# Three layer norms taken by row tiles, the second tile's last sums in a bank of their own, and three unread products dropped

## The edit

Norms 0, 3 and 4 are taken tile by tile: add, statistics, Ln and Exp, scaling and transpose of a tile no longer wait for the other tile. In norms 3 and 4 the last sums are issued tile 0 first; those of tile 1 go to another bank (2 or 0) and are added to `Y` afterwards, so that VectorE may read bank 6 before they end. At norm 0 the order of TensorE, ScalarE and VectorE around the last self-attention units changes, one key transpose goes between the two tiles' transposes, and two go behind the first query products. At norm 3 one of the key products goes behind the transposes. Three matmuls whose result nobody reads, issued while norm 4 runs, are dropped.

```diff
-    late = [("kt0", i) for i in range(2, 7)] + [("q0", 0), ("kt0", 7)] + [("q0", i) for i in range(1, NP)]
+    late = [("kt0", i) for i in range(2, 6)] + [("q0", 0), ("kt0", 6), ("q0", 1), ("kt0", 7)] + [("q0", i) for i in range(2, NP)]
...
+BY_TILE = (0, 3, 4, 5)
+NORMS = [sum(NT if n in BY_TILE else 1 for n in range(L)) for L in range(6)]
...
+        Y3p, Y4p = ps[:, 2, 0:D], ps[:, 0, 0:D]
...
-            def transposes(L):
+            def transposes(L, between=None):
                 for t in range(NT):
+                    if t == 1 and between:
+                        between()
                     pe.wait_ge(ln_done, NT * (L - 1) + t + 1)
...
+            def weigh4_last():
+                for t in range(NT):
+                    for u in (2, 3):
+                        pe.wait_ge(U4.pt_ready, u + 1)
+                        for q in range(2):
+                            for j in range(2):
+                                rows = slice(64 * j, 64 * j + 64)
+                                last = mm((Yp[rows, 0, :], Y4p[rows])[t], PTx[:, u % 2, q, t, j * T:(j + 1) * T], VO[:, 2 * u + q, 2 * t + j, :],
+                                          start=t == 1 and u == 2 and q == 0, stop=u == 3 and q == 1, skip_group_check=True)
+                    last.then_inc((y4_done, y_done)[t], 1)
...
             turn0(3)
+            cross_keysT0(0)
+            weigh0_self(3)
             project0_self(2)
-            weigh0_self(3)
-            for i in range(2):
-                cross_keysT0(i)
+            cross_keysT0(1)
             project0_self(3)
-            for i in range(2, 6):
+            for i in range(2, 4):
                 cross_keysT0(i)
...
-            transposes(1)
-            cross_keysT0(6)
+            transposes(1, lambda: cross_keysT0(4))
+            cross_keysT0(5)
...
-                if i == 0:
-                    cross_keysT0(7)
+                if i < 2:
+                    cross_keysT0(6 + i)
... in project (norm 3's sums)
+                if u == NU - 1:
+                    for t in range(NT):
+                        for half in range(KD):
+                            last = mm((Yp[:, 0, :], Y3p)[t], VT[:, u % 2, half * CN + t * P:half * CN + (t + 1) * P],
+                                      wo_w[:, KD * u + half, :], start=t == 1 and half == 0, stop=half == KD - 1, skip_group_check=True)
+                        last.then_inc((y3_done, y_done)[t], 1)
+                    return
...
-            for i in range(1, 4):
+            for i in range(1, 3):
                 keys1(i)
             transposes(4)
+            keys1(3)
...
-            weigh_pairs(U4, 4, NU - 1)
-            for _ in range(3):
-                mm(bank(0), ident, VO[:, 0, 0:2, :].rearrange("p b n -> p (b n)"), start=True, stop=True)
+            weigh4_last()
             transposes(5)
... ScalarE
+            def ln_tile(L, n, t):
+                act.wait_ge(ln_var, NORMS[L] + n + 1)
+                act_(std[:, t:t + 1], mv[:, t, 1:2], ACT.Ln, bias=eps5).then_inc(ln_log, 1)
+                act.wait_ge(ln_log, NORMS[L] + n + 1)
+                act_(rstd[:, t:t + 1], std[:, t:t + 1], ACT.Exp, scale=-0.5).then_inc(ln_std, 1)
...
-            for i in (0, 1, 2, 4):
+            ln_tile(0, 0, 0)
+            for i in (0, 1, 2):
                 turned_keys(i)
-            ln_rstd(0)
+            ln_tile(0, 1, 1)
+            turned_keys(4)
             xt_copy(1)
... VectorE
+            def last_tile_apart(L, done, apart):
+                v.wait_ge(done, 1)
+                order.then(tt(Y[:, 0, :], Yp[:, 0, :], X[:, 0, :], ALU.add))
+                partly = order.count(tt(Y[:, 1, :], Yp[:, 1, :], X[:, 1, :], ALU.add))
+                tile_stats(0)
+                if L == 4:
+                    tile_norm(L, 0, 0)
+                v.wait_ge(y_done, L + 1)
+                v.wait_ge(v_own, partly)
+                tt(Y[:, 1, :], apart, Y[:, 1, :], ALU.add).then_inc(y_read, 1)
+                v.wait_ge(y_read, L + 2)
+                tile_stats(1)
+                if L == 3:
+                    tile_norm(L, 0, 0)
+                tile_norm(L, 1, 1)
...
             weighed0(2)
+            v.wait_ge(d_x, 16)
+            tt(Y[:, 0, :], Yp[:, 0, :], X[:, 0, :], ALU.add).then_inc(y0_read, 1)
+            v.wait_ge(y0_read, 1)
+            tile_stats(0)
             weighed0(3)
+            tile_norm(0, 0, 0)
...
-            layer_norm(0, beside=lambda: turned_keys(3))
+            v.wait_ge(y_done, 1)
+            tt(Y[:, 1, :], Yp[:, 1, :], X[:, 1, :], ALU.add).then_inc(y_read, 1)
+            v.wait_ge(y_read, 2)
+            tile_stats(1)
+            tile_norm(0, 1, 1)
+            turned_keys(3)
             turned_keys(5)
-            turned_keys(6)
...
-            layer_norm(3, beside=second_keys)
+            last_tile_apart(3, y3_done, Y3p)
+            second_keys()
```

More of the change, by code:

```diff
@@ L243, in build @@
         step_mm, step_free = sem("step_mm"), {b: sem(f"step_free{b}") for b in (0, 1, 3, 4, 5, 7)}
-        y_sum = sem("y_sum")
+        y_sum, y0_read = sem("y_sum"), sem("y0_read")
+        y3_done, y4_done = sem("y3_done"), sem("y4_done")
         xt_psum, xt_ready = sem("xt_psum"), sem("xt_ready")
@@ L601, in project0, with weigh4 @@
                 last.then_inc(y_done if u == NU - 1 else U1.o_done, 1)
-            def weigh_pairs(U, L, u):
-                pe.wait_ge(U.pt_ready, u + 1)
+            def weigh4(u):
+                pe.wait_ge(U4.pt_ready, u + 1)
                 if u == 0:
-                    pe.wait_ge(y_read, L + 1)
+                    pe.wait_ge(y_read, 5)
                 for q in range(2):
@@ L611, in weigh_pairs @@
                             last = mm(ps[64 * j:64 * j + 64, 6, t * D:(t + 1) * D], PTx[:, u % 2, q, t, j * T:(j + 1) * T],
-                                      VO[:, 2 * u + q, 2 * t + j, :], start=u == 0 and q == 0 and t == 0, stop=u == NU - 1 and q == 1,
+                                      VO[:, 2 * u + q, 2 * t + j, :], start=u == 0 and q == 0 and t == 0, stop=u == 1 and q == 1 and t == 1,
                                       skip_group_check=True)
-                last.then_inc(y_done if u == NU - 1 else U.o_done, 1)
+                last.then_inc(U4.o_done, 1)
+            def weigh4_last():
+                for t in range(NT):
+                    for u in (2, 3):
+                        pe.wait_ge(U4.pt_ready, u + 1)
+                        for q in range(2):
[4 more added lines that the diff above has]
+                    last.then_inc((y4_done, y_done)[t], 1)
             pe.wait_ge(d_first, 16)
@@ L670, in weigh0_self @@
                 pe.wait_ge(U0.pt_ready, u + 1)
+                if u == 3:
+                    pe.wait_ge(U0.ot_v, 3)
                 for m in range(4):
@@ L681, in project0_self @@
                     pe.wait_ge(d_a0o, 16)
+                if u == 2:
+                    pe.wait_ge(y0_read, 1)
                 last = mm(Yp[:, t, :], OT0[:, u % 2, :], a0o_w[:, hf, :], start=u == 0, stop=hf == 1, skip_group_check=True)
@@ L919, in project @@
                         last = mm(Yp[:, t, :], VT[:, u % 2, half * CN + t * P:half * CN + (t + 1) * P], wo_w[:, KD * u + half, :],
-                                  start=u == 0 and half == 0 and t == 0, stop=u == NU - 1 and half == KD - 1, skip_group_check=True)
-                last.then_inc(y_done if u == NU - 1 else U3.o_done, 1)
+                                  start=u == 0 and half == 0 and t == 0, stop=u == NU - 2 and half == KD - 1 and t == 1, skip_group_check=True)
+                last.then_inc(U3.o_done, 1)
             values_out("v1", 4, 1, x1o_w, 2, True)
@@ L1000, in _ @@
                     score4(3)
-                weigh_pairs(U4, 4, u - 1)
-            weigh_pairs(U4, 4, NU - 1)
-            for _ in range(3):
-                mm(bank(0), ident, VO[:, 0, 0:2, :].rearrange("p b n -> p (b n)"), start=True, stop=True)
+                if u < 3:
+                    weigh4(u - 1)
+            weigh4_last()
             transposes(5)
@@ L1027, in ln_rstd @@
             def ln_rstd(L):
-                act.wait_ge(ln_var, L + 1)
+                act.wait_ge(ln_var, NORMS[L] + 1)
                 act_(std[:], mv[:, :, 1], ACT.Ln, bias=eps5).then_inc(ln_log, 1)
-                act.wait_ge(ln_log, L + 1)
+                act.wait_ge(ln_log, NORMS[L] + 1)
                 act_(rstd[:], std[:], ACT.Exp, scale=-0.5).then_inc(ln_std, 1)
+            def ln_tile(L, n, t):
[3 more added lines that the diff above has]
+                act_(rstd[:, t:t + 1], std[:, t:t + 1], ACT.Exp, scale=-0.5).then_inc(ln_std, 1)
             def values_copy(vo, p, half):
@@ L1304, in _, with turned_keys1 @@
             act.preload_act_table_set("natural_log_exp_and_others")
-            for k in (0, 2, 3):
+            def turned_keys1(k):
                 step_copy(kT1[:, 2 * k:2 * k + 2, :].rearrange("p h n -> p (h n)"), ("k1", k))
-                if k == 0:
-                    ln_rstd(3)
```

(45 more changed lines are left out.)

## The computation

```python
x = _layernorm(x + _L0_attn_ref(x, ...), axis=-1)              # norm 0
x = _layernorm(x + _L0_xattn_ref(x, ctx_1024, ...), axis=-1)   # norm 1
x = _layernorm(x + _L0_ffn_ref(x, ...), axis=-1)               # norm 2
x = _layernorm(x + _L1_attn_ref(x, ...), axis=-1)              # norm 3
x = _layernorm(x + _L1_xattn_ref(x, ctx_1024, mask, ...), axis=-1)  # norm 4
x = _layernorm(x + _L1_ffn_ref(x, ...), axis=-1)               # norm 5
# attention and cross attention, per head (16 heads):
#   softmax(q k^T * scale) v, heads concatenated, @ Wo
# feed-forward: (silu(x Wg * sg) * (x Wu * su)) Wd * sd
```

## Where the time went without the edit

| | |
|---|---|
| time, median of 3 runs | 242.56 us (242.3 to 243.63) |
| profiled execution, its own time | 242.26 us |
| its span, slowest core (core 6) | 240.4 us (cores: 237.5 to 240.4) |
| mean granted TensorE clock, cores | 0.983 to 0.996 |
| busy, TensorE / VectorE / ScalarE / GpSimd | 90% / 55% / 48% / 22% |
| core 6, 44 to 46 us: TensorE busy, granted clock | 1.12 of 2 us, 0.76 |
| core 6, 46 to 48 us: TensorE busy, granted clock | 2.00 of 2 us, 0.50 |
| core 6, 218 to 220 us: TensorE busy, granted clock | 1.90 of 2 us, 1.00 |
| VectorE add of one tile, 128 x 256 (norm 5) | 0.42 us |

### Profiler output for the unedited kernel

One profiled execution on the slowest core, in us unless ns is written; L12 is line 12 of the kernel. 1 busy time (PEld: TensorE's weight loads), 2 busy tenths in 40 slices (PEclk: granted clock), 3 DMA queues, 4 the chain that ended last, 5 costly groups with the idle time before them and its releaser, 6 DMA issues.

```text
span 240.4 us, 4340 instructions; the slowest of 8 cores (237.5 to 240.4 us)
## 1 busy us (share of the span) xinstructions
PE 216.4 (90%) x1762; PEld 163.9 (68%) x1767; DVE 132.9 (55%) x296; ACT 115.2 (48%) x220; POOL 52.6 (22%) x58
## 2 busy tenths in 40 slices
PE   3699998799999999999997889999999899988990
PEld 1453666577777886697664546788887788654990
DVE  0178994674877003557499696394315228635345
ACT  2023566222557212656458695726673453543452
POOL 1647399300000000000000000123430060492001
PEclk9999999799999999999999999999999999999996
DMA  6999964999339800000000000920000000000001
GB/s 165 262 354 316 353 225 154 308 296 327 146 127 300 275 3 0 0 3 1 0 3 3 3 0 0 253 113 0 0 0 3 0 3 0 4 0 0 3 0 44
DMA packets 3620, 24.32 MB, mean 101 GB/s; under 512 B 560, under 2 KB 1040, under 8 KB 2320
## 3 DMA queue, kind: packets, MB, share of 16 engines
q1 hardware_dynamic: 3600, 24.04, 31.4%
HBM read 23.77 MB, written 0.26 MB: 100 GB/s over the span
## 4 chain that ended last, share of the span: by engine, by line
PE 56%; ACT 13%; DVE 10%; DMA 8%; POOL 5%; SPq 4%; issue 3%; DVEq 0%
DMA HL<-in_f 8%; PE ps L779 7%; PE ps L512 7%; PE ps L598 6%; PE ps L560 5%; PE ps L908 4%; PE ps L987 4%; SPq L304 4%; PE ps L472 3%; PE ps L793 3%; POOL S_r L386 3%; POOL S L391 3%; PE ps L950 2%; PE ps L919 2%; ACT S L1219 2%
## 5 line engine op out<-in xcount | busy, mean ns | idle before, releaser
L1021 ACT ACTIVATE S<-ps 128x512 f32<-128x512 f32 x36 | 21.0, 593 | 37.0 <-PE ps L446 14.5
L397 POOL TENSOR_TENSOR S_r<-S,S_r 128x1024 fp32r<-128x1024 f32 x4 | 9.6, 2393 | 125.9 <-ACT S_r L1297 125.9
L779 PE MATMUL ps<-HL_r,S_r 128*128 128x256 f32 x136 | 18.3, 283 | 1.2 <-ACT HL_r L1184 1.0
L779 PEld LDWEIGHTS ps<-HL_r,S_r 128*128 128x128 f32 x136 | 16.9, 188 | 2.2 <-issue 1.7
L512 PE MATMUL ps<-first,S 128*128 128x256 f32 x64 | 16.4, 405 | 0.0
L1351 DVE TENSOR_TENSOR Y<-ps,X 128x512 f32<-128x512 f32 x4 | 2.8, 692 | 24.3 <-PE ps L598 16.2
L472 PE MATMUL ps<-S,VT 128*64 128x256 f32 x128 | 15.8, 387 | 0.0
L560 PEld LDWEIGHTS ps<-S 128*64 128x64 f32 x384 | 12.2, 137 | 3.9 <-issue 3.9
L908 PE MATMUL ps<-OT,S 128*128 128x256 f32 x64 | 14.5, 379 | 0.0
L598 PE MATMUL ps<-S,OT 128*128 128x256 f32 x64 | 14.4, 381 | 0.0
L560 PE MATMUL ps<-S 128*64 128x64 f32 (+1 forms) x384 | 13.9, 225 | 0.5 <-issue 0.3
(11 more groups left out here) (226 smaller groups left out, 455.4 us busy)
## 6 DMA issues: line engine op xcount, KB each, us to landing
S<-in_x_q SPq DMA_DIRECT2D x2, 2048.0 KB, 17.8
S<-in_x SPq DMA_DIRECT2D x1, 3072.0 KB, 14.7
S<-in_l_o SPq DMA_DIRECT2D x1, 3072.0 KB, 22.8
S<-in_x_o SPq DMA_DIRECT2D x2, 1024.0 KB, 15.3
S<-in_l_comp SPq DMA_DIRECT2D x1, 2048.0 KB, 14.0
S<-in_f SPq DMA_DIRECT2D x1, 2048.0 KB, 9.9
S<-in_x_k SPq DMA_DIRECT2D x2, 512.0 KB, 9.9
S<-in_x_v SPq DMA_DIRECT2D x1, 1024.0 KB, 13.1
```

The lines of the kernel that those rows point to most:

```text
L397: g.tensor_tensor(x1q_lo[:, :, cut], x1q_w[:, :, cut], x1q_hi[:, :, cut].bitcast(F32), ALU.subtract).then_inc(q1_wlo, 1)
L779: last = mm(ps[:, 2 + 2 * s + j % 2, 0:CN], w[s][:, k, j * P:(j + 1) * P], x[:, k, :], start=n == 0 and k == 0, stop=n == len(gu) - 1 and ...
L1021: act_(dst, bank(b), ACT.Copy).then_inc(step_free[b], 1)
```

## Measured

The edit hardly moved the run time (+0.44%).

The changed kernel takes 244.16 us (median of 21 runs), the kernel before 242.62 us in the same series; the ratio of the comparable runs is 1.0044, with a 95% interval of 1.0029 to 1.0060: about 1.1 us slower.

What follows compares the result with a forecast made beforehand. The prediction took TensorE's waits at three layer norms as the cost to cut: 2.2 + 0.75 + 0.85 = 3.8 us, plus 0.3 for an avoided clock fall, from 242.62 to 238.5 us, range 236.5 to 240.8.

Steps and rivals of the forecast that it cites:

- by themselves they give nothing: Fifth norm: the dropped products end at 219.55, just before the transposes, so dropping them alone gains nothing.
- the strongest way to the slower side: Fifth norm: TensorE idle over 2 us, clock falls, feed-forward at half speed; about 243.5 us; slower by over 0.5%: 0.04.
- up to 1.3 us for a fallen clock: After the first norm: seven query matmuls take 0.39 us each instead of 0.22; avoiding this is worth up to 1.3 us.
- The first norm: forecast 2.2 us: First norm, taken by tiles: queries start near 44.3 instead of 46.51, 2.2 us earlier.
- only swap places with idle time: First norm: moving the last two key transposes only swaps them with idle time.
- The avoided clock fall at the first norm: Query matmuls after the first norm: a shorter gap may avoid the half clock; 0.3 us counted of up to 1.3.
- The fourth and fifth norm: forecast 0.75 + 0.85 us: Gaps from sums to transposed X, 3.6 us each: working by tiles gains 0.75 us at the fourth, 0.85 at the fifth.

## Looking back

### Why the forecast of 238.5 us was wrong

**The main cause.** The change is slower because it drops the three unread products; the clock that this costs outweighs what the tile-by-tile norms give. The products computed nothing that was used, but they kept TensorE busy through the fifth norm. Without them TensorE works 0.41 us in 2 us of the gap before the last feed-forward, the granted clock falls from 2.4 to 1.2 GHz on six of eight cores, and the first 36 matmuls of that stage take 6.00 to 6.66 us instead of 4.46 to 4.56. With the three products put back and all the rest of the change kept, the kernel takes 0.9956 of the time before; without them 1.0044. Taken out of the kernel before, with nothing else touched, their absence cost 0.82% (2.0 us, four runs), and the clock fell on all eight cores. The two differences, 0.88% and 0.82%, agree.

**The step that failed.** The prediction said of the dropped products that they end just before the transposes, "so by themselves they give nothing". As to waits this is true: with them put back the transposes end 3.4 us after the last sums, as on the cores without them whose clock stayed up. But it priced them by waits only. The clock stood in the text as the strongest way to the slower side, with 243.5 us as its time and a chance of 0.04 for anything over 0.5% slower, though the profile before had its own case: at the first norm, with TensorE busy 1.1 of 2 us from 42 to 44 us and again from 44 to 46, the clock was at 0.50 from 46 us on the slowest core. The gap left by the products is emptier (0.41 of 2 us). Such a gap does not always cost the clock: three cores kept theirs at the first norm, one of them with TensorE busy 0.70 of 2 us. But the slowest of eight cores sets the time, so a fall should have been the likeliest case, not the tail. The price that the text had in the same rows, up to 1.3 us for a fallen clock, was not subtracted at the fifth norm either; it measured 1.5 to 2.2 us. That 243.5 us lies near what 1.0044 makes of the time before (243.7) is luck: that sum gave back more than a gain of 3.8 us, and the runs show half that gain and about 2 us given back.

**The first norm: forecast 2.2 us, worth 1.0, and on cores with a late GpSimd almost nothing.** On cores with a steady clock the queries start 1.49 us earlier (8.85 instead of 10.34 us from the start of GpSimd's key scaling). The forecast came to 8.4; it put the scaling of a tile at 0.4 us, and beside GpSimd's key scaling it took 0.70. The sum held that the last two key transposes "only swap places with idle time". They do not: one more of them now stands among the query products, where TensorE had no idle time, and the stretch from the first query product to the last feed-forward's input is 0.4 us longer with this part alone (173.35 instead of 172.95 us). That leaves about 1.05 us. On cores where GpSimd starts its key scaling late, and in the kernel after these include the three that end last, TensorE waits 2.1 to 3.4 us at the moved key transpose, and the clock falls. With the old order it waits on such cores too (3.58 us on the latest one measured), so the new order shortens the way from the start of the key scaling to the queries by only about 0.5 us there, 9.7 instead of 10.2 in the mean, and the longer stretch behind takes that back. The forecast read this norm off one core, on which GpSimd started at 35.9 us. With this part alone the kernel took 0.9988 of the time before (0.9966 to 1.0009).

**The avoided clock fall at the first norm, counted with 0.3 us, did not come.** In the kernel before, five of eight cores lose the clock between 40 and 49 us (one of them at 40, where GpSimd started at 36.91; the other four in the norm's own gap). After, four of eight lose it, between 39 and 44 us: they are those where GpSimd is late, and the gap is the one at 36 to 39 us in which TensorE waits for it. The norm's own gap costs no core the clock any more.

**The fourth and fifth norm: forecast 0.75 + 0.85 us, worth about 0.7 together** (with these parts alone and the products kept, 172.2 instead of 172.95 us from the first query product to the last feed-forward's input; ratio 0.9980, interval 0.9963 to 0.9996). At the fourth, 3.6 us from sums to transposed X became 3.2, and at the fifth 3.6 became 3.4 on a core whose clock stayed up. At the fifth, tile 0 was indeed handed over early (VectorE starts on it 1.7 us before the sums end), but VectorE does tile 0 in full before it looks at tile 1: it idles 0.60 us for ScalarE's rstd, scales tile 0 until 215.92, and adds tile 1's last sums at 215.96, though they had ended at 215.15. The text knew that VectorE is still at tile 0, and took too little off for it. Whether another order of these two steps would regain the 0.8 us was not tried.

**The sum as measured.** On cores with a steady clock at the first norm about 1.05 + 0.75 = 1.8 us are gained up to the last feed-forward, half of the forecast 3.8; in the kernel after itself it is 1.49 us up to the queries and 0.33 behind them (172.62 instead of 172.95). Late cores gain less at the first norm, and where the clock falls 1.5 to 2.2 us are lost. In the profiled execution the latest core reaches the last feed-forward's input at 219.46 instead of 220.45 us, and the kernel's last stage, 20.0 us before, takes 21.6 to 22.3 us on the two cores that end last.

### What to carry to other kernels

A matmul whose result nobody reads may be there for the clock: before it is dropped or a gap is widened, look at what TensorE does for the few microseconds before each dense stage, on every core, and count a stretch of that stage at half clock as lost if the profile has a fallen clock after a gap of like size. When a norm is shortened, fill what remains of its gap; here the filler cost nothing and 0.88% hung on it. Read a stage that waits for a load or for GpSimd on the core where it is latest, since an order that gained 1.5 us on the early cores gained only about 0.5 us on the late ones.

### What the runs showed of the hardware beyond that

- The same gap does not cost every core. At the fifth norm, with TensorE idle 0.82 us, busy 0.44 and idle 1.71 us again, the clock fell on six cores of eight in one kernel; with 2.88 us idle at a stretch it fell on eight of eight in another. Each fall cost 1.5 to 2.2 us in the next 36 matmuls.
- A VectorE scaling of a 128x256 tile from SBUF to SBUF took 0.41 us while GpSimd was idle (at 217.66 us in the kernel after) and 0.69 to 0.70 us while GpSimd scaled keys (at 39.33 and 42.37 us on its core 5). Two of them took 0.73 us without GpSimd and 1.79 us when its int8 conversions ran beside them. The Trainium skill, "SBUF — State Buffer", section "Who interferes with whom", says that VectorE and GpSimd share one pair of ports, as a lock held for a whole instruction. These durations agree with the sharing; how long a lock is held they do not show.
